# A two-layer attention and mixture-of-experts kernel: new instruction orders and PSUM banks, LayerNorm statistics summed along the free axis

### What is the reference?

```python
def _layernorm(x, axis=-1, eps=1e-05):
    m = jnp.mean(x, axis=axis, keepdims=True)
    v = jnp.var(x, axis=axis, keepdims=True)
    return (x - m) / jnp.sqrt(v + eps)
...
    x = x + _L0_xattn_ref(_layernorm(x, axis=-1), ctx_768, L0_xattn_Wq, L0_xattn_Wk, L0_xattn_Wv, L0_xattn_Wo, L0_xattn_bo)
    x = x + _L0_ffn_ref(_layernorm(x, axis=-1), L0_ffn_w_gate, L0_ffn_w1_e, L0_ffn_w3_e, L0_ffn_w2_e, L0_ffn_w1_s, L0_ffn_w3_s, L0_ffn_w2_s)
    x = x + _L1_xattn_ref(_layernorm(x, axis=-1), ctx_768, L1_xattn_Wq, L1_xattn_Wk, L1_xattn_Wv, L1_xattn_Wo)
    x = x + _L1_ffn_ref(_layernorm(x, axis=-1), L1_ffn_router_w, L1_ffn_experts_bias, L1_ffn_w1, L1_ffn_w3, L1_ffn_w2, L1_ffn_sw1, L1_ffn_sw3, L1_ffn_sw2)
```

### What was edited?

The orders of TensorE, ScalarE, VectorE and GpSimd are replaced as a whole, and with TensorE's list the bank of nearly every product; the order of the DMA queue is the same. A helper `need` emits a wait only when the engine has not yet waited for that count of that semaphore; waits that stood on the first step of a kind stand on every step through it. The number of steps and the arithmetic of the products are the same. In the LayerNorm, -mean and variance + eps come from two reductions along the free axis, with eps held as a third column beside mean and variance. After the residual of the first mixture, VectorE's wait for its own write moves to the next LayerNorm's beginning.

```diff
 PROGRAM = {
     "PE":
...
-        "onT.5 expT.3.0 score1.1 expR.4 wo1.5 mT.1 wo1.7 rest1.4.6 expT.2.5 pv1 expR.2 expR.5 pv1 expT.2.0 " +
-        "xT.7 expT.5.3 rest1 expT.2.1 expT.7.0 gate.5 h3.2 pv1 pv1 h3.4 oT.0 h1.6 oT.7 cwT.5 h1.1 h3.3 h1.0 " +
-        "h1.5 h1.1 h3.0 onT.5 h3.7 down.1 h1.5 h1.4 h1.2 wo1.5 h1.4 h1.2 h1.6 wo1.4 h3.2 h1.6 h1.4 down down " +
...
-        "down h1.1 down h3.6 down h1.0 down h3.3 down yT.7 down yT.6 last_down.3 yT.7 yT.5 last_down.6 ",
...
+        "expT.6.3 expT.0.4 xT.7 rest1 h1.6 expT.3.7 expT.2.0 gate.4 h1.3 h3.7 h1.0 pv1 pv1 cwT.2 h1.6 h1.4 h1.3 h1.0 " +
+        "h3.6 h1.4 h1.1 h1.2 oT.4 h1.0 h3.3 h1.4 h3.1 down.5 down h3.6 oT.7 h1.2 down h3.3 h3.0 down onT.7 h3.2 h3.4 " +
+        "h3.1 h1.7 wo1.6 wo1.3 down down h1.6 h3.7 h1.3 down h3.0 h3.2 h1.3 xT.6 down h1.4 down gate.3 h1.1 down h1.4 " +
...
+        "h3.2 down down yT.1 yT.4 yT.7 last_down.2 last_down.1 ",
...
-        mv = sb("mv", [P, B, T, 2])
+        mv = sb("mv", [P, B, T, 3])
...
+        reached = {}
+
+        def need(eng, semaphore, n):
+
+            at = (id(eng), id(semaphore))
+            if n > reached.get(at, 0):
+                eng.wait_ge(semaphore, n)
+                reached[at] = n
+
         def wait_filled(eng, key):
 
             k, n, _ = uses[key]
-            eng.wait_ge(bank_ready[k], n)
+            need(eng, bank_ready[k], n)
...
         def wait_moved(eng, key):
 
-            eng.wait_ge(*reads_of(key))
+            need(eng, *reads_of(key))
...
+            note(dve.memset(mv[:, :, :, 2], EPS))
...
+                    if s == 2:
+                        wait_moved(dve, ("y", 1, b))
                     settle()
...
-                        note(dve.bn_aggr(mv[:, b, t, :], stats[:, b, t, :]))
+                        note(dve.bn_aggr(mv[:, b, t, 0:2], stats[:, b, t, :]))
                     settle()
-                    note(dve.tensor_scalar(neg_mean[:, b, :], mv[:, b, :, 0], -1.0, None, ALU.mult))
-                    dve.tensor_scalar(vareps[:, b, :], mv[:, b, :, 1], EPS, None, ALU.add).then_inc(var_ready, 1)
+                    note(dve.tensor_reduce(neg_mean[:, b, :], mv[:, b, :, 0:1], AX, ALU.add, negate=True))
+                    dve.tensor_reduce(vareps[:, b, :], mv[:, b, :, 1:3], AX, ALU.add).then_inc(var_ready, 1)
...
-                    wait_moved(dve, key)
...
-            def product3(dst, w_hi, w_lo, s, b, first):
-
-
-                if first:
-                    pe.wait_ge(xT_rounded, position[("xT", s, b)])
+            def product3(dst, w_hi, w_lo, s, b):
+
+                need(pe, xT_rounded, position[("xT", s, b)])
                 pe.matmul(dst, w_hi, xT_hi[:, b, :], start=True, stop=False)
                 pe.matmul(dst, w_lo, xT_hi[:, b, :], start=False, stop=False)
-                if first:
-                    wait_moved(pe, ("xT", s, b))
+                wait_moved(pe, ("xT", s, b))
                 return pe.matmul(dst, w_hi, xT_lo[:, b, :], start=False, stop=True)
```

More of the change, by code:

```diff
@@ L152 @@
     "PE":
[24 rows of a table removed]
-    "ACT":
-        "kT split lnB kT xT kT kT lnB q xT q split " + 16 * "score " +
-        "pT score score pT k1 pT score pT score score split score pv pv score pv pv place_k1 score score " +
-        "score score score split score score place_k1 pT score score place_k1 lnB pT k1 pT xT split k1 pT " +
[3 rows of a table removed]
[L184 to L190, removed]
@@ L191 @@
-    "DVE":
[L192 to L205, removed]
@@ L206 @@
-    "Pool":
[L207 to L210, removed]
[23 rows of a table added]
+    "ACT":
+        "lnB split kT xT kT kT kT lnB q xT split q score score score score score score score score score score score " +
+        "score score score score score k1 pT pT score score score score pT pT split score place_k1 score score score " +
+        "pv pv split pv place_k1 score pv score split score score score score place_k1 pT score score k1 lnB place_k1 " +
[3 rows of a table added]
+        "lnB xT exp exp qd exp mT q1copy q1copy q1copy q1copy expR expR exp exp exp exp od exp exp exp mT exp od " +
+        "split expR exp exp onT exp expR exp mT exp exp exp exp expR lnB expR exp xT exp exp exp exp exp exp exp " +
+        "split route h1 cwT h1 h1 od h1 h1 h1 hsplit h1 h1 split h1 hsplit split od hsplit h1 hsplit h1 h1 hsplit h1 " +
+        "hsplit onT h1 hsplit h1 hsplit h1 hsplit lnB xT h1 hsplit hsplit h1 h1 hsplit route h1 hsplit h1 hsplit " +
+        "hsplit h1 h1 h1 cwT hsplit h1 hsplit hsplit h1 h1 hsplit hsplit hsplit ycopy h1 hsplit ycopy hsplit h1 h1 " +
+        "hsplit h1 hsplit hsplit hsplit h1 hsplit hsplit h1 h1 hsplit hsplit h1 hsplit hsplit hsplit hsplit h1 ycopy " +
+        "ycopy ",
@@ new lines @@
+    "DVE":
+        "lnA sel lnA xT q vf1 vf q xT score score score score score score score q norm q score vf vs score score norm " +
+        "score score pT q score score pT norm score score q pT score norm score pT score k1 pT score pT pT pT score " +
+        "score score norm score norm score score score score wo score score pT norm pT wo score lnA score pT norm pT " +
[7 rows of a table added]
+        "h3 hsplit lnA h3 hsplit hsplit h3 xT hsplit h3 gate route hsplit hsplit h3 h3 route hsplit hsplit h3 h3 h3 " +
+        "hsplit h3 hsplit h3 hsplit h3 hsplit hsplit h3 hsplit h3 hsplit h3 hsplit hsplit h3 h3 hsplit h3 h3 hsplit " +
+        "h3 h3 hsplit hsplit h3 hsplit hsplit h3 hsplit res hsplit h3 h3 hsplit hsplit h3 h3 hsplit hsplit h3 res res " +
+        "res last_res last_res ",
@@ new lines @@
+    "Pool":
+        "lnA split lnA bo norm norm split norm norm place_k1s norm split bo norm norm lnA norm place_k1s split lnA " +
+        "split weigh weigh split weigh weigh weigh weigh weigh weigh lnA weigh weigh weigh weigh split split weigh " +
+        "place_k1s weigh split weigh split weigh place_k1s lnA split lnA split split weigh split weigh weigh weigh " +
+        "weigh weigh weigh weigh weigh weigh weigh weigh lnA weigh weigh split weigh weigh weigh weigh weigh weigh " +
+        "weigh weigh weigh weigh weigh weigh weigh weigh weigh weigh weigh weigh ",
@@ L211 @@
     "SP":
-        "store spread spread spread spread spread fetch store spread spread spread spread spread place_max " +
-        "fetch place_max place_max place_max store spread spread spread spread spread store spread spread " +
-        "spread spread spread out out out out ",
+        "store spread spread spread spread spread fetch store spread spread spread spread spread place_max fetch " +
+        "place_max place_max place_max store spread spread spread spread spread store spread spread spread spread " +
@@ L215 @@
+        "spread out out out out ",
 }
@@ L816, in _ @@
                         wait_moved(act, ("k1", g))
-                        if g == 0:
-                            act.wait_ge(loaded["const"], 16 * N_CONST)
+                        need(act, loaded["const"], 16 * N_CONST)
                     k = k_stack[:, g % 2, :].bitcast(F32).rearrange("p (b c) -> p b c", b=B)
@@ L1196, in _ @@
                     p = step[1]
-                    if p == 0:
-                        pe.wait_ge(loaded["ctx"], 16 * N_CTX)
+                    need(pe, loaded["ctx"], 16 * N_CTX)
                     filled(pe.matmul(bank(step)[:, 0:B * CP], wk0[:, p * P:(p + 1) * P],
@@ L1201, in _ @@
                 elif kind in ("vf", "vf1", "vs", "vs1"):
+                    need(pe, loaded["ctx"], 16 * N_CTX)
                     if kind in ("vf", "vs"):
-                        if step == ("vf", 0):
-                            pe.wait_ge(loaded["ctxv"], 16)
+                        need(pe, loaded["ctxv"], 16)
                         w, k = wv0, CD
                     else:
-                        if step == ("vf1", 0):
-                            pe.wait_ge(loaded["kv1"], 16 * N_KV1)
+                        need(pe, loaded["kv1"], 16 * N_KV1)
                         w, k = wv1, CD + 1
@@ L1237, in _ @@
                     s, b = step[1:]
-                    if (s, b) == (0, 0):
-                        pe.wait_ge(loaded["ident"], 16)
+                    need(pe, loaded["ident"], 16)
                     for t in LN_ORDER:
@@ L1245, in _ @@
                     b, p = step[1:]
-                    if (b, p) == (0, 0):
-                        pe.wait_ge(lo_of["wq0"], 1)
+                    need(pe, lo_of["wq0"], 1)
                     c = slice(p * P, (p + 1) * P)
-                    filled(product3(bank(step), wq_hi0[:, c], wq_lo0[:, c], 0, b, p == 0), step)
+                    filled(product3(bank(step), wq_hi0[:, c], wq_lo0[:, c], 0, b), step)
                 elif kind == "scores":
@@ L1270, in _ @@
                     r = (b * T + t) % 2
-                    if k == 0:
-                        pe.wait_ge(prob_normed, position[("norm", b, t)])
+                    need(pe, loaded["ident"], 16)
+                    need(pe, prob_normed, position[("norm", b, t)])
```

(10 more changed lines are left out.)

### What does the profiler show before the change?

One profiled execution on the slowest core, in us unless ns is written; L12 is line 12 of the kernel. 1 busy time (PEld: TensorE's weight loads), 2 busy tenths in 40 slices (PEclk: granted clock), 3 DMA queues, 4 the chain that ended last, 5 costly groups with the idle time before them and its releaser, 6 DMA issues.

```text
span 229.6 us, 4315 instructions
## 1 busy us (share of the span) xinstructions
PE 223.2 (97%) x1389; PEld 166.7 (73%) x1389; DVE 164.1 (71%) x482; ACT 152.8 (67%) x376; POOL 126.4 (55%) x127
## 2 busy tenths in 40 slices
PE   7999999999999999999999999999999999999994
PEld 3576765965889898889535563588878888888883
DVE  3689984788667963699948983564867785776874
ACT  2579999986679445672689778876464554645561
POOL 2866742899046927857492107208499500996540
PEclk9999999999999999999999999999999999999999
DMA  6790000000029925900600000027000003700002
GB/s 207 202 302 7 0 3 0 0 3 1 3 80 238 370 105 148 218 3 4 217 3 3 3 1 6 0 67 305 0 0 0 3 0 97 274 0 4 0 0 91
DMA packets 10172, 17.04 MB, mean 74 GB/s; under 512 B 3715, under 2 KB 5540, under 8 KB 9766
## 3 DMA queue, kind: packets, MB, share of 16 engines
q1 hardware_dynamic: 9926, 16.45, 23.0%
q10 hardware_dynamic: 224, 0.32, 0.4%
HBM read 16.08 MB, written 0.62 MB: 73 GB/s over the span
## 4 chain that ended last, share of the span: by engine, by line
PE 86%; ACT 6%; DVE 4%; POOL 2%; issue 1%; DVEq 0%; POOLq 0%
PE psum L1181 12%; PE psum L1185 11%; PE psum L1182 11%; PE psum L1354 7%; ACT prob L749 5%; PE psum L1416 5%; PE psum L1362 4%; PE psum L1364 3%; PE psum L1363 3%; PE psum L1472 3%; PE psum L1300 3%; PE psum L1312 3%; PE psum L1437 2%; PE psum L1276 2%; PE psum L1189 2%; PE psum L1460 2%
## 5 line engine op out<-in xcount | busy, mean ns | idle before, releaser
L703 POOL TENSOR_TENSOR act_s<-act_s,spread 128x512 f32<-128x512 f32 x35 | 44.3, 1289 | 20.2 <-DMA spread<-cw 14.1
L1181 PE MATMUL psum<-xT_hi,w_hi 128*128 128x512 f32 x108 | 43.9, 406 | 0.0
L1185 PE MATMUL psum<-xT_lo,w_hi 128*128 128x512 f32 x108 | 42.3, 391 | 0.0
L1182 PE MATMUL psum<-xT_hi,w_lo 128*128 128x512 f32 x108 | 42.1, 390 | 0.0
L798 ACT CAST q<-psum 128x512 fp32r<-128x512 f32 x35 | 20.4, 587 | 21.4 <-PE psum L1364 15.1
L1009 DVE TENSOR_TENSOR q<-psum,q 128x512 fp32r<-128x512 f32 x35 | 23.8, 687 | 13.5 <-ACT q L798 13.0
L788 ACT ACTIVATE act_s<-psum 128x512 f32<-128x512 f32 x39 | 23.1, 597 | 12.3 <-PE psum L1185 7.9
L1152 DVE TENSOR_REDUCE neg_max<-psum 128x2 f32<-128x308 f32 x64 | 26.2, 472 | 4.6 <-PE psum L1416 4.4
L703 POOL TENSOR_TENSOR hid<-hid,spread 128x512 f32<-128x512 f32 x13 | 16.5, 1286 | 18.7 <-DMA spread<-cw 14.4
L652 POOL TENSOR_TENSOR rstd<-vareps,minus_half 128x4 f32<-128x4 f32 x8 | 8.1, 1018 | 33.4 <-DVE vareps L910 33.4
L646 POOL TENSOR_TENSOR w_lo<-w_src,w_hi 128x768 fp32r<-128x768 f32 x12 | 21.8, 1835 | 8.6 <-ACT w_hi L718 8.6
(11 more groups left out here) (173 smaller groups left out, 467.0 us busy)
## 6 DMA issues: line engine op xcount, KB each, us to landing
spread<-cw SPq DMA_DIRECT2D x16, 256.0 KB, 4.6
spread<-cw SPq DMA_DIRECT2D x6, 512.0 KB, 5.6
w_src<-in_w SPq DMA_DIRECT2D x2, 1152.0 KB, 5.1
w_src<-in_w SPq DMA_DIRECT2D x1, 2304.0 KB, 10.9
spread<-cw SPq DMA_DIRECT2D x8, 128.0 KB, 2.9
w<-in_w SPq DMA_DIRECT2D x1, 576.0 KB, 6.6
out<-X SPq DMA_DIRECT2D x4, 128.0 KB, 1.8
wv<-in_wv SPq DMA_DIRECT2D x2, 192.0 KB, 4.8
```

Of the source, the lines that this page charges most:

```text
L703: pool.tensor_tensor(g, g, spread[:, slot, :], ALU.mult).then_inc(weighed, 1)
L1181: pe.matmul(dst, w_hi, xT_hi[:, b, :], start=True, stop=False)
L1182: pe.matmul(dst, w_lo, xT_hi[:, b, :], start=False, stop=False)
L1185: return pe.matmul(dst, w_hi, xT_lo[:, b, :], start=False, stop=True)
```

### How long did it take before?

| | |
|---|---|
| median of three runs | 231.06 us (230.94 to 231.07) |
| profiled execution, its own time | 231.44 us |
| its span | 229.6 us |
| TensorE busy | 223.2 us, 97% |
| VectorE busy | 164.1 us, 71% |
| ScalarE busy | 152.8 us, 67% |
| GpSimd busy | 126.4 us, 55% |
| TensorE in the chain that ended last | 86% |
| ScalarE, VectorE and GpSimd in that chain | 6%, 4%, 2% |
| mean granted TensorE clock | 0.998 of full speed |

### What did the forecast say?

The prediction took TensorE to bound the kernel, with 1.6 us of visible idle time in three stretches and more hidden. About 1.2 us recovered net, everything else counted as nothing, led from 231.06 to 229.9 us, range 227.9 to 231.9 us.

### Did it help?

The edit hardly moved the run time (-0.43%).

The changed kernel takes 230.31 us (229.64 to 230.63, ten runs) beside 231.46 us (230.94 to 231.92, ten runs) for the kernel before. The ratio is 0.9957, with a 95% interval of 0.9945 to 0.9969: 0.4% faster.

What follows compares the result with a forecast made beforehand.

Steps and rivals of the forecast that it cites:

- TensorE bounds the kernel, and an order can only win standing time.: Whole kernel: TensorE is busy 223.2 of 229.6 us; a new order only takes back or adds time in which it stands.
- About 1.2 us recovered.: Net gain from the visible 1.6 us idle in three stretches and the hidden part, less what new places lose.
- The LayerNorm reductions count as nothing.: LayerNorm: two reductions replace two operations on four columns at about the same length, so no cost was counted.
- After 150 us almost nothing is to be had.: Behind 150 us: almost no gain, since TensorE is continuously fed there.
- The `cwT` just fits.: Last mixture: `cwT` comes about 4.1 us after the gate and routing takes 3.7 us, so it just fits.
- The end has the same length.: Kernel's end: the same four transposes and two products behind one `down`, within about 0.3 us of the same length.
- The other side's way: Full stretches: TensorE stands behind slower readers, four waits of 0.4 us, giving 232.2 us; chance of slower by over 0.2%: 0.29.

### Why was the prediction right?

The forecast was 229.9 us against 231.06 us, a gain of 1.2 us. Measured were 230.31 against 231.46 us, a gain of 1.15 us. The time and the direction hold, but two steps missed, the size of the gain and the price of the new statistics, and they nearly cancelled each other. That the number came out within 0.05 us of the forecast gain is luck.

**The main cause of the outcome**: the new orders feed TensorE more closely in both attention stages, and the new statistics' third column, which displaces the later tiles by 32 bytes, gives part of it back in the three-pass products of the mixtures, the last one above all. With the old statistics put back, and so the tiles at their old addresses, the new orders took 229.32 us beside 230.95 us, 1.6 us less. With the old orders the code part of the change took 232.85 us beside 231.32 us, 1.5 us more, and a bare displacement of the kernel before did as much: 233.03 us with 32 bytes and 232.85 us with 64, both beside 231.30 us. In the 1.6 us the waits once per count are still contained. They were not run alone; beside the old orders the code part, waits included, costs about what the bare displacement costs (1.5 beside 1.7 us), so no large share is theirs there.

**TensorE bounds the kernel, and an order can only win standing time.** Right, if the standing hidden in the busy time counts. Its lost time, the intervals from one matmul to the next beyond the usual ones, fell by 1.2 us up to 60 us and by 1.6 us between 110 and 150 us, the two attentions, which is where idle time had been seen. That TensorE's busy time is 223.2 us before and 223.0 us after is a coincidence of two effects: it is 221.3 us with the new orders and the tiles unmoved, and 224.8 us with the old orders and the tiles displaced. The full stops behind GpSimd's probabilities (0.5 us), VectorE's maxima (0.5 us) and ScalarE's exponentials (0.4 us) are gone.

**"About 1.2 us recovered."** This term was too small. It took the visible idle time of 1.6 us in three 15 us stretches as the measure, but the orders gain 1.6 us with the tiles unmoved and 2.5 us (232.85 to 230.31 us) with displaced tiles, though those two medians come from different sets of runs. Visible idle time was also the wrong measure: over the whole span it fell from 6.4 us to only 5.8 us with the whole change, and to 6.1 us with the tiles unmoved, where the kernel gained 1.6 us. Most of the orders' gain thus came out of the part hidden in the busy time, and the second attention, which I had not named, gave most: its lost time fell from 7.21 to 5.61 us. There the intervals between neighbouring score products of 308 columns make 8.1 us before (39 of them, the longest 0.79 us) and 6.7 us after (38, the longest 0.25 us). Nor do the gains of parts add up. With the new code and the new order only up to 108 us the kernel took 232.64 us, and with the new order only behind 108 us 232.25 us, against 232.85 us with none. The lists have to fit each other where one stage hands over to the next.

**"The LayerNorm reductions count as nothing."** This step failed, and it is the one with a mechanism that the forecast did not have. As instructions they cost nothing: the two new ones take 158 and 151 ns, the two old ones took 170 and 162 ns. But `[P, B, T, 3]` in place of `[P, B, T, 2]` lengthens a tile by 32 bytes a partition and moves every tile behind it. I read the diff's operations and not its layout. In the traces the last mixture's passes then start 231 to 232 ns apart instead of 227 ns. With a bare 64-byte displacement the lost time rises by 1.46 us behind 150 us, which is 4.7 ns for each of the 312 passes there, and by 0.25 us in the first mixture; in the two attentions it rises by 0.06 and 0.11 us, which is nothing. The timed cost was 1.5 to 1.8 us beside the old orders and 0.6 to 0.8 us beside the new ones.

**"After 150 us almost nothing is to be had."** Right for gain, wrong as a bound: this stretch lost 1.3 us, the lost time rising from 0.29 to 1.60 us. With the tiles unmoved it is 0.84 us, so some 0.5 us of the loss belong to the new order, 0.3 us of it to TensorE's wait behind ScalarE's copy at the tail. A stage in which TensorE is fed all the time has no idle time to win, but it is where a slower pass costs in full.

**"The `cwT` just fits."** The transpose of the routing weights behind the last mixture's first gate was to find them ready. Right. The new list has three h products and two pv1 steps between the gate and `cwT`. VectorE's routing and TensorE in the kernel after:

```profile
144.20 0.23 DVE L1025 TENSOR_REDUCE psum<-psum 128x32 f32<-128x64 f32 x1 [2.02 <-PE psum L1328]
...
147.68 0.21 DVE L1112 TENSOR_TENSOR cw<-w_un,psum 128x32 f32<-128x32 f32 x1
```

```profile
146.28 1.92 PE L1478 MATMUL psum<-probT,v 128*32 128x512 f32 x16
148.13 0.28 PE L1335 MATMUL psum<-ident,cw 128*32 128x128 f32 x1
```

The weights are there at 147.89 us, the pv1 steps end near 148.1 us, and `cwT` starts at once. Only the weight load had to wait, under cover of the matmuls.

**"The end has the same length."** The length is right: from the start of the last `down` pass to the end it is 229.6 - 224.34 = 5.3 us before and 228.8 - 223.53 = 5.3 us after. The count was not: in either list three of the four transposes come behind the last `down`, not four.

**The other side's way** (TensorE behind slower readers in stretches that had been full) came about only in small: in the first mixture, which had no visible idle time, TensorE now stands 0.2 us behind VectorE's hidden tile. Where the lists were cut at 108 us it stood 0.98 us behind VectorE's maxima.

**What stays open** is why a displaced layout spaces the passes further apart. Displacements of 32, 64 and 128 bytes all do it, so the remainder of an address by one of these does not decide it. Which tile matters was not tried, nor larger displacements. The first attention's three-pass products, whose weights move too, keep their spacing with 64 bytes (231.6 ns before, 231.5 ns then, 18 intervals), so moved weights alone need not do it. That the added unused tile does it by its mere presence is ruled out for the whole change and for the new code with the old orders, which have none and show 231.5 and 232.0 ns.

By the Trainium skill, page "SBUF — State Buffer", section "Operand start alignment", a 4-byte operand may start at any multiple of 4 bytes, and the page says of the rule: "This is about legality, not speed". All the starts here are allowed; the runs add that equally allowed layouts differ by 0.7% in time. The Trainium skill's page "TensorE: Matmul & The Clock Gate", section "Back-to-back issue gap", gives N / 2.4 + 2.5 ns for an isolated matmul at full clock, which is about 216 ns for 512 columns, and about 131 ns for a sustained stream of weight loads and matmuls of 512 columns. This case's passes, each with a weight load of its own, are 227 to 233 ns apart at a granted clock of 1.00. The first figure is near them but does not tell the two layouts apart, the second is not reached here, and the measurement decides.

### What carries over to other kernels?

Where an engine is busy all the time, check what a small edit does to the layout before calling it free: put the new tile last, or keep the old tile's size, and compare the spacing of equal instructions in the two traces, which shows a cost that no list of waits does. To tell an order's gain from a code change's cost, run the new code with the old order. Do not price a schedule by halves: a cut pays at its seam. Here TensorE stood 0.98 us at one seam, and its busy time fell by 0.58 us in the 15 us around the other. Do not take the visible idle time for all that an order can win either: with the tiles unmoved it fell by 0.3 us, and the median by 1.6 us.

### What did the runs show of the hardware?

Moving the SBUF tiles behind a small one by 32, 64 or 128 bytes, with the same instructions in the same order and PSUM banks, raised the mean spacing of 512-column passes over rounded float32 from 227.0 ns to 232.2, 232.4 and 231.4 ns behind 175 us, and the time by 0.75%, 0.66% and 0.69%. Between 60 and 110 us, the first mixture, the mean rose from 230.5 to 233.1 ns (83 intervals). Another form did not change: the 128-column passes of the first mixture's down products have a median spacing of 112 ns in the kernel before and in that of the new code with the old orders.
